# One attention layer on eight cores: streamed operands issued from ScalarE's queue, one rotation moved, sums stored earlier, blocks of the second output pair moved

**Profile.** One profiled execution on the slowest core, in us unless ns is written; L12 is line 12 of the kernel. 1 busy time (PEld: TensorE's weight loads), 2 busy tenths in 40 slices (PEclk: granted clock), 3 DMA queues, 4 the chain that ended last, 5 costly groups with the idle time before them and its releaser, 6 DMA issues.

```text
span 3298.3 us, 39241 instructions; the slowest of 8 cores (3280.8 to 3298.3 us)
## 1 busy us (share of the span) xinstructions
PE 3055.1 (93%) x14017; PEld 1366.7 (41%) x14017; DVE 2509.2 (76%) x2496; ACT 2137.4 (65%) x2210; POOL 194.5 (6%) x278
## 2 busy tenths in 40 slices
PE   4999998799899999989999998999999899979999
PEld 3444443344344444434444443444344343334444
DVE  7755555588788888878888887888888789845555
ACT  6000004689798988979898897989899799800000
POOL 0000001000000100000010000001000000001000
PEclk8999999899899999999999998999999999989999
DMA  9899997435553754465365456537553733477875
GB/s 265 164 206 196 206 202 153 138 128 165 136 169 129 163 171 134 131 160 174 109 171 159 132 151 167 155 114 171 166 144 130 182 123 91 143 164 172 174 177 128
DMA packets 252841, 520.59 MB, mean 158 GB/s; under 512 B 145376, under 2 KB 161760, under 8 KB 236520
## 3 DMA queue, kind: packets, MB, share of 16 engines
q1 hardware_dynamic: 213192, 380.70, 36.3%
q0 software_dynamic: 39456, 137.38, 24.8%
HBM read 577.24 MB, written 62.39 MB: 194 GB/s over the span
## 4 chain that ended last, share of the span: by engine, by line
PE 70%; DMA 14%; SPq 6%; DVE 5%; issue 3%; ACT 2%; DVEq 0%; POOLq 0%
PE p_sc L512 11%; PE p_ctx L527 11%; PE p_ctx L529 11%; PE p_sc L515 11%; PE p_q L387 9%; SPq L1428 6%; PE p_sc L536 5%; DMA xring<-xops 4%; DMA part<-cb 3%; PE p_q L536 3%; PE p_ctx L536 3%; DMA cb<-xt 2%; PE p_sc L442 2%; PE p_q L442 1%; PE p_ctx L442 1%
## 5 line engine op out<-in xcount | busy, mean ns | idle before, releaser
L683 ACT ACTIVATE ex<-p_sc 128x1024 bf16<-128x1024 f32 x2048 | 2030.9, 1027 | 273.0 <-PE p_sc L515 222.4
L1102 DVE TENSOR_TENSOR pair<-ex 128x2048 bf16<-128x2048 bf16 x512 | 624.6, 1220 | 319.7 <-ACT ex L683 318.3
L527 PE MATMUL p_ctx<-ex,V 128*128 128x512 bf16 x2048 | 787.9, 385 | 7.8 <-DMA V<-kvc,btcols 7.5
L512 PE MATMUL p_sc<-qt,KT 128*128 128x512 bf16 x2048 | 785.8, 384 | 5.0 <-ACT ex L683 3.2
L529 PE MATMUL p_ctx<-ex,V 128*128 128x512 bf16 x2048 | 786.8, 384 | 0.0
L515 PE MATMUL p_sc<-qt,KT 128*128 128x512 bf16 x2048 | 784.0, 383 | 0.0
L387 PE MATMUL p_q<-xring,ws 128*128 128x512 bf16 x1680 | 622.7, 385 | 147.9 <-DMA xring<-xops 114.4
L981 DVE TENSOR_TENSOR acc<-acc,pair 128x2048 f32<-128x2048 f32 x224 | 511.9, 2285 | 3.3
L512 PEld LDWEIGHTS p_sc<-qt,KT 128*128 128x128 bf16 x2048 | 202.5, 99 | 288.3 <-ACT ex L683 54.8
L387 PEld LDWEIGHTS p_q<-xring,ws 128*128 128x128 bf16 x1680 | 166.1, 99 | 359.9 <-issue 168.3
L527 PEld LDWEIGHTS p_ctx<-ex,V 128*128 128x128 bf16 x2048 | 202.2, 99 | 252.5 <-issue 17.3
(11 more groups left out here) (166 smaller groups left out, 2149.4 us busy)
## 6 DMA issues: line engine op xcount, KB each, us to landing
xring<-xops SPq DMA_DIRECT2D x105, 2048.0 KB, 9.9
fslot<-wf POOLq DMA_DIRECT2D x64, 512.0 KB, 11.8
oslot<-wo POOLq DMA_DIRECT2D x64, 512.0 KB, 13.1
ws<-wq POOLq DMA_DIRECT2D x60, 512.0 KB, 10.8
xr<-x SPq DMA_DIRECT2D x16, 1024.0 KB, 13.4
cb<-xt SPq DMA_DIRECT2D x64, 256.0 KB, 13.8
part<-cb SPq DMA_DIRECT2D x64, 256.0 KB, 13.6
recip<-inverse SPq DMA_DIRECT2D x32, 512.0 KB
```

The costliest lines, as they stand in the source:

```text
L512: m0 = t.matmul(p_sc[i % 2][:, 0:512], kt, q[:, 0:512], start=True, stop=True)
L527: t.matmul(p_ctx[:, 0:512], v, ex[:, e:e + 512], start=(tc == 0), stop=(tc == 63))._wait_ge(s_ex, TILE[j, tc] + 1)
L683: s.activation(ex[:, e:e + R], p_sc[i % 2][:, :], AF.Exp, scale=ISQ)._wait_ge(s_sc, i + 1).then_inc(s_ex, 1)
L1102: v.tensor_add(pair[g % 3][:, :], e01, e23)._wait_ge(s_ex, TILE[j, 4 * g + 3] + 1).then_inc(s_pr, 1)
```

**Timings so far.**

- three runs of the kernel: 3296.2, 3309.33 and 3570.54 us, median 3309.33
- profiled execution: 3299.88 us
- its span on the slowest core (core 2): 3298.3 us
- spans of the eight cores: 3280.8 to 3298.3 us
- mean granted TensorE clock, share of 2.4 GHz: 0.968 to 0.973
- matmul busy on core 2: 3055.1 us, 93%
- VectorE, ScalarE busy: 2509.2 us (76%), 2137.4 us (65%)

**Task.**

```python
xn = layernorm(x)                            # x: 2 x 4096 x 4096
q  = rope(xn @ Wq)                           # 32 heads of 128
K, V = kv_cache[block_table]                 # 8 key/value heads, 8192 keys
ctx = softmax(q @ K.T / sqrt(128)) @ V       # 4 query heads to each K/V head
out = x + ctx @ Wo + xn @ W.T + b + lora(xn) # lora: one of four ranks for each token
```

**Patch.**

1. **Operands.** The nine calls of SyncE's `operand_after` are gone. ScalarE issues these loads, after a wait for `s_qp`, behind the exponential of the tiles in `OPERAND_AT`. Operands 0 and 1 stay with SyncE.
2. **Rotation.** `rotate_product(m, 3)` stands behind group 0 of the even head, ahead of `transpose_sums`, and no longer behind group 1.
3. **Staged sums.** `keep_staged` stands behind `f_out(p, 0)`, ahead of the next input and of the last two `f_out` of the pair.
4. **Second output pair.** The four weight blocks are loaded when the last query is rotated (`s_qr`, 64). Its rank block and first two sums are made ahead of `normalise(31)`. `spread_inverses(31)` is issued by ScalarE. The partial sums of the first pair are issued in tile 56 of head 31, and that of the second pair as soon as the accumulation is done.
5. **Places in memory.** `qt3`, `ob0` to `ob7`, and the slots 8, 10, 11 and 13 of `oslot` have other addresses, so that they no longer overlap what is live then.

```diff
+OPERAND_AT = ((0, 2), (0, 12), (0, 34), (0, 53), (1, 5), (1, 24), (1, 44))
...
+        def operand_after(n):
+            if n + 2 < 7 * NP_S:
+                row = (n + 2) % 7 * 128
+                s.wait_ge(s_qp, n + 1)
+                s.dma_start(out=xring[n % 2][:, :], in_=xops_h.ap()[row:row + 128, :]
+                            ).then_inc(s_xr[n % 2], 16)
...
+                if (j % 2, tt) in OPERAND_AT and j <= 2 * NP_S:
+                    n = 7 * (j // 2) + OPERAND_AT.index((j % 2, tt)) - 1
+                    if n >= 0:
+                        operand_after(n)
         take_context(31)
+        s.wait_ge(s_iv, 96)
+        s.dma_start(out=inv_h.ap()[31].rearrange("(b k) -> b k", k=32),
+                    in_=inv[2][:, :]).then_inc(s_io, 16)
+        s.wait_ge(s_io, 16 * 32)
+        s.dma_start(out=recip[:, :], in_=inv_h.ap()[31:32].partition_broadcast(128)
+                    ).then_inc(s_ii, 16)
...
+                if g == 0 and j % 2 == 0 and 0 < j <= 2 * NP_S:
+                    rotate_product(j // 2, 3)
                 if g == 0 and j > 0:
                     transpose_sums(j - 1)
...
-                if j % 2 == 0 and 0 < j <= 2 * NP_S and g == 1:
-                    rotate_product(m - 1, 3)
...
-        normalise(31)
-        operand_sums(31)
-
-        o_add(0, 0)
-        o_add(0, 3)
         rank_block(1)
         o_sum(1, S2)
         o_sum(1, S1)
+        normalise(31)
+        operand_sums(31)
+
+        o_add(0, 0)
+        o_add(0, 3)
...
-        g.wait_ge(s_cx, 2048)
-        g.wait_ge(s_pr, 8 + 16 * 32)
-        o_load(1, 1, 1, 1)
-        o_load(1, 1, 0, 3)
-        g.wait_ge(s_ac, 9 * 32)
-        o_load(1, 0, 1, 4)
-        o_load(1, 0, 0, 6)
+        g.wait_ge(s_qr, 64)
+        for (a, k), i in BLOCKS:
+            o_load(1, a, k, i)
...
             f_out(p, 0)
+            if 2 <= p < 14:
+                keep_staged(p - 2)
             if p + 2 < NP:
                 f_in(p + 2, 2)
...
-                keep_staged(p - 2)
                 keep(p - 2)
...
-            if j % 2 == 0 and 0 < j and stream:
-                operand_after(n - 1)
-            if j % 2 == 1 and stream:
-                operand_after(n + 3)
...
-                for q in (2, 3, 0, 1):
-                    o_in(0, q)
...
+        sy.wait_ge(s_cx, 64 * 31 + 56)
+        sy.wait_ge(s_pr, 8 + 16 * 31 + 14)
+        for q in (2, 3, 0, 1):
+            o_in(0, q)
...
-        spread_inverses(31)
+        sy.wait_ge(s_ac, 9 * 31 + 8)
         o_in(1, 2)
```

More of the change, by code:

```diff
@@ L271, in build @@
     raw = sba("raw", [128, R], BF16)
-    sba("at_pad2", [128, R], BF16)
+    qt.append(sba("qt3", [128, R], BF16))
     ws = [sba(f"ws{i}", [128, 2048], BF16) for i in range(4)]
@@ L280, in build @@
     cc = [sba(f"cc{i}", [128, 512], F32) for i in range(3)]
-    qt.append(sba("qt3", [128, R], BF16))
     atstk.close()
@@ L287, in build @@
     xo[6] = sbo("xo6", [128, 8192], BF16)
+    ob = [sbo(f"ob{i}", [128, 512], F32) for i in range(4)]
     oslot.update({i: sbo(f"oslot{i}", [128, 2048], BF16) for i in (8, 10)})
-    ob = [sbo(f"ob{i}", [128, 512], F32) for i in range(4)]
     xo.update({i: sbo(f"xo{i}", [128, 8192], BF16) for i in (1, 0, 5, 4, 2, 3)})
@@ L292, in build @@
     sbo("o_pad0", [128, 4096], BF16)
-    oslot.update({i: sbo(f"oslot{i}", [128, 2048], BF16) for i in (0, 1, 2, 3, 4, 5, 11, 13, 12, 6)})
+    oslot.update({i: sbo(f"oslot{i}", [128, 2048], BF16) for i in (0, 1, 2, 3, 4, 5)})
+    ob += [sbo(f"ob{i}", [128, 512], F32) for i in range(4, 8)]
+    oslot.update({i: sbo(f"oslot{i}", [128, 2048], BF16) for i in (12, 6)})
     sbo("o_pad1", [128, 4096], BF16)
-    ob += [sbo(f"ob{i}", [128, 512], F32) for i in range(4, 8)]
+    oslot.update({i: sbo(f"oslot{i}", [128, 2048], BF16) for i in (11, 13)})
     ostk.close()
@@ L1174, in vector_program @@
         order_inverses(31)
+        rank_block(1)
+        o_sum(1, S2)
+        o_sum(1, S1)
         normalise(31)
@@ L1179, in vector_program @@
         o_add(0, 3)
-        rank_block(1)
-        o_sum(1, S2)
-        o_sum(1, S1)
         for i in O_FIRST[2:]:
@@ L1478, in sync_program @@
             place_k(0, c)
-        def operand_after(n):
-            if n + 2 < 7 * NP_S:
-                sy.wait_ge(s_qp, n + 1)
-                operand_in(n + 2)
         for j in range(NJ):
-            h, n = j // 4, 7 * (j // 2)
+            h = j // 4
             new = j % 4 == 3 and h < 7
-            stream = j < 2 * NP_S
-            if j % 2 == 0 and 0 < j and stream:
-                operand_after(n - 1)
-            if j % 2 == 1 and stream:
-                operand_after(n + 3)
             if j == 31:
@@ L1501, in sync_program @@
                 spread_inverses(j - 1)
-            if j % 2 == 0 and stream:
-                operand_after(n)
             if new:
@@ L1506, in sync_program @@
                 place_k(h + 1, 0)
-            if j % 2 == 1 and stream:
-                operand_after(n + 4)
             if j % 4 == 0 and j > 0:
@@ L1530, in sync_program @@
                 operand(2, 0, 14)
-            if j % 2 == 0 and stream:
-                operand_after(n + 1)
             if new:
@@ L1535, in sync_program @@
                 place_k(h + 1, 1)
-            if j % 2 == 0 and stream:
-                operand_after(n + 2)
-            if j % 2 == 1 and stream:
-                operand_after(n + 5)
             if new:
```

**After the run.** The kernel now needs 5.7% less time.

The changed kernel takes 0.943 of the time of before, 95% interval 0.940 to 0.947. Its profiled execution is 3112.9 us, with a span of 3111.3 us on the slowest core (core 4), against 3299.88 and 3298.3 us before. In some executions some of the cores show a lower granted clock for part or all of the time; ratios leave such executions out, a kernel with too few others has no ratio here, and in a profile the text names the cores that it reads.

A forecast was written before the change was run, and what follows sets the result against it. The prediction took attention as bound by TensorE, 67.34 us a head, and the first stage as limited by DMA. It summed 3299.9 - 117.5 - 26.1 - 46.2 + 3 + 21 + 4 - 4 - 22 = 3112 us, range 3077 to 3190.

The forecast's parts named there:

- Operands and rotation, heads 1 to 29: Attention: 16 operand waits go, 117.5 us with clock, and seven rotation waits, 46.2 us; 3, 21 and 4 us come back.
- The floor of 29 x 67.34: Heads 1 to 29 at 67.34 us each, the undisturbed head 1 with TensorE busy throughout: 1952.9 us.
- The second operand, +3 and +21: Even heads: second operand just late, 0.4 us each in heads 2, 6, ... 26 and 3 us each in 4, 8, ... 28.
- Reading 7 waits of 23: Heads 1 to 29: 7 of TensorE's 23 waits are for the rotation, in heads not behind a late operand; 46.2 us.
- ScalarE's issues, +4: Attention: 103 operand issues of 0.384 us on ScalarE, 40 us if fully on the path, taken as 4 us.
- Head 0: Its one operand wait of 24.3 us goes, with 1.8 us of clock: 26.1 us gained.
- Staged sums: First stage: the earlier store ends VectorE's 57.6 us of idling; gain taken as 4 us, as the DMA engines limit.
- The tail: After attention: 22 us gained, 9 from 1/sum on ScalarE's queue, 4.5 from the second wait, 1.8 idle, 6.5 clock.
- A: Attention: the second operand lands in 15 us in all 14 heads, 98 in place of 24 us; 3186 us, chance 0.13.
- B: First stage gets slower, outputs behind the staged store: +31 in place of -4; 3147 us, chance 0.06.
- C: Operands not the cause, or replaced by equal waits elsewhere; only rotation and tail are won: 3228 us, chance 0.05.
- D: ScalarE held by its 103 issues at 4.85 us each: 3513 us; slower than before from 2.8 us an issue; chance 0.04.

The follow-up runs named there:

- the four issues: The changed kernel with every operand load of ScalarE cut into four DMAs of 0.5 MB: ratio 0.976, 3225.5 us.
- the order on SyncE: The changed kernel with all operands issued by SyncE, each ahead of the placement of keys that becomes ready with it: 3111.2 us profiled.
- the earlier operand: The changed kernel with the second operand's load behind an even head's first exponential instead of the third, 2 us earlier: ratio 0.941, 3111.6 us.

**Why the prediction was right, and where it was not.**

The time forecast was 3112 us, and the profiled execution took 3112.9. The likeliest case came, and its mechanism is shown for the two large terms. That the number fits to 1 us is luck: several terms were off and cancelled, and by the medians over the cores the gain is 195 us, not 188.

- **Operands and rotation, heads 1 to 29.** Forecast -117.5 - 46.2 + 3 + 21 + 4 = -135.7 us, measured -145.1. The floor of 29 x 67.34 = 1952.9 us was right; 28 us were expected to stay above it, 18.6 did. Both mechanisms are shown. But the two terms add up only as a pair. The rotation is worth 46 us while operands are late and 88 when they are not; the operands are worth 70 us alone and 112 once the rotation is early (medians over cores). Reading 7 waits of 23 was right for the pair; taken alone, either part is worth some 42 us more or less by whether the other is there.
- **The second operand, +3 and +21, was mis-sized.** Together the even heads of core 4 take 11.6 us more than 67.34 each, 9.9 in heads 4, 8, ... 28 and 1.7 in the others; but 14 x 0.21 = 2.9 of these are there also when no operand is waited for. So the second operand costs 8.7 us, nearly all in heads 4, 8, ... 28, in place of 24. A landing of 12.9 us was taken; it was 10.0 to 11.1 on core 4.
- **ScalarE's issues, +4, were 0**, as the Trainium skill's rule has it (Advanced Engine Details and Errata, Sequencer and Instruction Queues); the trace shows it at all 103 issues. With four at a place the cover ends.
- **A cost that was not in the sum**: the stall of head 3, 7.0 us on the slowest core. The prediction asked how the placements delay the operands, never how the operands delay the placements.
- **Head 0**: -24.4 us against -26.1 forecast.
- **Staged sums**: -4 forecast; 0 on the slowest cores, and by the medians between 0 and +3, within the scatter. The waits of VectorE did go, as said, and TensorE's did not.
- **The tail**: -22 forecast, -17.5 measured on the slowest cores and -14.7 by the medians (480.9 to 466.2 us from head 31's first exponential), and the cause of its largest term was wrong. The step read "8.3 us for 4 KB that stood behind the large loads of SyncE's queue". It did not stand behind them in the queue: it was issued when ready and took 8.3 us to land beside the weight blocks. Moving it to ScalarE is worth under 2 us, tried with the blocks early; loading the blocks earlier, with VectorE's order, is worth 13 to 14. The prediction priced those at 4.5.

The rivals. A (late landing in all 14 heads) did not come for the operands, but small DMAs beside large ones do land late, the placements in the changed kernel and 1/sum in the one before. B did not come in size: at most 3 us of its 31, if any. C and D did not come; D had to reach 2.8 us an issue to make the kernel slower than before, and the four issues show that a place with 1.7 us already costs.

The changed kernel stays the fastest measured here, with the order on SyncE and the earlier operand at the same time as it.

**What to carry to other kernels.**

When a load is late, compare its issue with the end of what it waits for, and the issue with the landing: the first gap is the queue's order, and a reorder cured it here on either engine; the second is what else moves then. Waits that hide one another are priced in the order in which they go: undo each alone before you credit it. An issue is free as far as the instruction beside it covers it, and a buffer of two passes on what is over, whatever the engine's mean idle time is.

**What was not expected of the hardware.**

- Small DMAs that land in 2.0 to 3.3 us take 7.5 to 9.9 beside a 2 MB load, on another queue or on the same, while the load keeps its 9.5. Gathers and weight blocks beside them do it too: up to 12.5 us in the kernel before with no operand under way, up to 21.4 in the changed one.
- A second to fourth DMA issued by ScalarE in a row takes some 0.45 us and not 0.33, and up to 2.6.
- The time of the slowest of eight cores is set by rare stalls: three different kernels, whose medians over the cores lie 7 us apart in heads 1 to 29 (1956, 1960, 1963), end within 3 us of each other.
